# Local attention with keys on the partitions, rotary parts summed in their transposes, and a token shift by product, in the last stage of an eight-core kernel

## The chip, the cores and the metric

The program runs on the eight cores of one Trainium2 chip (two dies, cores 0 to 3 and 4 to 7). Each core works on its own two sequences. The metric is the time on the device in microseconds of the slowest core, median over timed runs. Beside it stands one profiled execution, of which the slowest core, core 3, has a trace; all times of engines come from there.

## What the reference computes

Two gated blocks of cross-attention with feed-forward, and last a small transformer of two layers on tokens of 128 numbers. Only that transformer concerns the change:

```python
def _layer(x, wqkv, qs, ksc, wo, lg, lb, w1, b1, w2, b2):
    h = shift_token(x)                       # channels 64 to 127 come from the token before
    q, k, v = split(h @ wqkv, 3)             # 8 heads of 64
    q = l2norm(q) * qs
    k = l2norm(k) * ksc
    q, k = rotary_xpos(q, k)
    o = local_attention(q, k, v)             # 8 * q k^T, a key is seen from i-64 to i, softmax
    x = x + o @ wo
    h = layernorm(shift_token(x)) * lg + lb
    a, g = split(h @ w1 + b1, 2)             # 341 each
    return x + (a * gelu(g)) @ w2 + b2
...
for l in range(2):
    x = _layer(x, wqkv[l], ...)
```

The reference's attention works in blocks of 64 queries that see their own block and the one before. The input is 16 sequences of 256 tokens, so a core has two sequences of two tiles of 128 tokens.

## The kernel before

The function `transformer` is stage four. Two sequences (0 and 1) go through it interleaved. The table `ORDER4`, written by hand for one layer and used for both, lists units such as `0.P.3`: sequence, kind, number. Every engine walks the same list and does its part of each unit it has one in; in what follows a unit is a word of that table. TensorE writes its units into four PSUM banks in rotation (`tr_work`) and the scores of each sequence into a pair of banks of its own (`tr_score`, 1024 columns). The function `reader` names for each kind the last engine operation that reads its bank; TensorE waits for the reader of the unit four fills back before it fills a bank.

The units of one layer and sequence, with the lines of the profile:

- A0 turns the token rows (L1854); ScalarE (L1945, L1946) and VectorE (L2032, L2033) copy high and low halves, one of them displaced by a token, into `t_hT_hi` and `t_hT_lo`.
- P, six of them, project queries, keys and values in three split products of 512 columns (L1860 to L1862). Of a query or key part ScalarE takes the rows (L1980) and their squares (L1984), GpSimd multiplies the rows by the first rotary table (`part_a`, L1818), VectorE the swapped halves by the second (`part_b`, L2041, L2042), reduces the squares to norms (L2046, L2052), adds the two parts (`tr_rotated_s`, L2049) and scales keys by their inverse norm (`k_unit`, L2056). GpSimd makes the inverse norms (L1822).
- TQ and TK turn queries and keys (L1870), ScalarE or VectorE copies them (L1986, L2059).
- S, three for each layer and sequence, has the scores with queries on the partitions: two products of the mask with the identity (L1879), then products of head pairs on the upper and lower 64 rows of the array (L1886). VectorE takes the row's top (L2067) and makes the bias (L2070). ScalarE's exponential (L1994) takes scale and bias for each head, since the query's inverse norm is in the scale, and sums the denominators as it goes: eight instructions for the first tile, eight for the two halves of the second.
- PT turns the weights (L1894, 96 in all), ScalarE or VectorE copies them (L1952). PV multiplies values, 64 columns a head (L1904, 96 products in all). VectorE divides by the denominators (L2082).
- OT turns the output (L1909), ScalarE copies it (L1999), WO projects it (L1929), VectorE adds it (L2086). C0, C1 and C2 are the transposes of the second token shift and the layer norm (L1913, L1916, L1920), F the first feed-forward product (L1924, L1925), F2 the second (L1934).

The wait for a bank is, in the code of before:

```python
what, j = u
if what == "PT":
    return q.e[f"pT_done{j % 2}"], FILLS4 * l + j // 2 + 1
```

## Time and profile before

| | us |
|---|---|
| timed runs, median (lowest to highest) | 513.11 (509.95 to 521.02) |
| profiled execution | 508.0 |
| its span, core 3 (all cores) | 506.2 (496.5 to 506.2) |
| TensorE busy in the span | 418.4 |
| VectorE, ScalarE, GpSimd busy | 328.4, 277.6, 140.2 |

Core 3 was granted a mean TensorE clock of 0.922, the other cores 0.912 to 0.931. A row of a group has the line, the engine (PE is TensorE, PEld its loads of the stationary side, DVE VectorE, ACT ScalarE, POOL GpSimd), the operation, what it writes and reads, and a count. "In brackets" after a row stands how long the engine was idle ahead of it and what it waited for. A busy PE is a PE with matmuls in flight, whose ends are modelled; the start of the next row is the safer reading of how long one took.

### The profile page before, as it was taken

The page shows a single profiled execution, that of the slowest core. Times are in us where ns is not written, and L with a number is a line of the kernel's source. Part 1 is how long each engine was busy: PE and PEld are TensorE (multiplying, and loading weights), DVE is VectorE, ACT ScalarE, POOL GpSimd, SP SyncE. Part 2 cuts the span into 40 slices and gives each one's busy share as a digit, 9 for nine tenths or more (in the row PEclk, how much of TensorE's full clock was granted, in tenths as well). Part 3 has the DMA queues.
Part 4 walks back from the last instruction along what each step waited for, and adds up shares of the span by engine and source line. Part 5 has one row for each costly group of instructions (what it writes and reads, how often), then busy time and mean ns, then how long its engine had stood idle before and what let it go on. Part 6 is the DMA issues. An engine that isn't in the chain of part 4 may idle for free. (4 is left out here: it accounts for less than half of the span.)

```text
span 506.2 us, 8734 instructions; the slowest of 8 cores (496.5 to 506.2 us)
## 1 busy us (share of the span) xinstructions
PE 418.4 (83%) x3211; PEld 291.3 (58%) x3211; DVE 328.4 (65%) x729; ACT 277.6 (55%) x532; POOL 140.2 (28%) x185
## 2 busy tenths in 40 slices
PE   8895999999899999579989858966359988378986
PEld 7333555554455543358878747954237776246875
DVE  4379678999799940365466565635976535995435
ACT  2362577878677889344343333435456745449543
POOL 3439626524320000140000140005762011780000
PEclk9798899999899999769999977996799999788999
DMA  5322525325212000195000000000000000000000
GB/s 93 91 45 53 87 65 122 78 55 126 61 18 58 2 3 1 51 280 150 24 1 2 0 1 1 2 1 0 0 1 1 1 2 1 0 0 1 2 1 22
DMA packets 20956, 19.02 MB, mean 38 GB/s; under 512 B 13199, under 2 KB 18376, under 8 KB 20914
## 3 DMA queue, kind: packets, MB, share of 16 engines
q1 hardware_dynamic: 17202, 12.06, 9.5%
q0 software_dynamic: 3712, 6.41, 6.1%
q8 instruction: 26, 0.43, 0.3%
q14 instruction: 16, 0.13, 0.1%
HBM read 11.84 MB, written 0.79 MB: 25 GB/s over the span
## 5 line engine op out<-in xcount | busy, mean ns | idle before, releaser
L906 DVE TENSOR_REDUCE a1m_maxima<-a1m_side 128x1 f32<-128x512 f32 (+1 forms) x208 | 126.0, 665 | 19.4 <-PE a1m_side L674 18.9
L848 ACT ACTIVATE a1m_probs<-a1m_score 128x1024 f32<-128x1024 f32 (+1 forms) x104 | 106.3, 1025 | 29.3 <-PE a1m_score L737 28.7
L674 PE MATMUL a1m_side<-a_k,a_q 64*128 64x512 f32 (+1 forms) x256 | 76.0, 419 | 4.0 <-DMA a_k<-a_k_lo 3.5
L737 PE MATMUL a1m_score<-a_q,a_k 64*128 64x256 f32 (+1 forms) x416 | 73.8, 311 | 0.0
L768 PE MATMUL a1m_o<-a1m_probs,a_v 128*9 128x256 f32 (+1 forms) x832 | 65.1, 385 | 2.8 <-ACT a1m_oT L855 1.3
L674 PEld LDWEIGHTS a1m_side<-a_k,a_q 64*128 64x128 f32 x256 | 39.2, 189 | 47.1 <-issue 23.7
L737 PEld LDWEIGHTS a1m_score<-a_q,a_k 64*128 64x128 f32 (+1 forms) x416 | 46.9, 183 | 7.9 <-issue 7.9
L1994 ACT ACTIVATE arena<-tr_score,tr_bias_s,tr_q_factor_s 128x128 f32<-128x128 f32 (+1 forms) x64 | 30.1, 496 | 3.3 <-DVE tr_bias_s L2070 3.2
L338 POOL DMA_DIRECT2D a_k<-a_k_hi x28 | 14.3, 519 | 60.3 <-ACT a1m_shift_rows L823 53.0
L1818 POOL TENSOR_TENSOR tr_part_a_s<-tr_qk_rows_s,t_rot_a 128x512 f32<-128x512 f32 x16 | 23.9, 1518 | 18.5 <-ACT tr_qk_rows_s L1980 15.5
L161 POOL MEMSET ln_power<- 128x4 f32 x4 | 0.4, 104 | 101.4 <-POOLq L91 101.3
L1183 ACT ACTIVATE m_silu<-ln_h 128x512 f32<-128x512 f32 (+1 forms) x24 | 14.4, 598 | 22.8 <-PE ln_h L1153 22.8
L768 PEld LDWEIGHTS a1m_o<-a1m_probs,a_v 128*9 128x9 f32 (+1 forms) x832 | 12.4, 88 | 20.4 <-ACT a1m_probs L848 6.0
L1904 PE MATMUL tr_work<-tr_v_s,tr_rotated_s 128*128 128x64 f32 x192 | 22.7, 275 | 1.5 <-ACT tr_rotated_s L1952 1.5
L1904 PEld LDWEIGHTS tr_work<-tr_v_s,tr_rotated_s 128*128 128x128 f32 x192 | 22.1, 192 | 2.4 <-issue 1.2
L1870 PE MATMUL tr_work<-identity,tr_rotated_s 128*128 128x128 f32 x32 | 5.9, 314 | 21.0 <-DVE tr_rotated_s L2049 21.0
L1196 DVE TENSOR_TENSOR m_hid<-m_silu,ln_h 128x512 f32<-128x512 f32 (+1 forms) x24 | 16.4, 684 | 9.5 <-PE ln_h L1153 8.9
L1165 PE MATMUL ln_y<-m_w3T,m_hid 128*128 128x128 f32 (+1 forms) x192 | 22.6, 274 | 0.0
L1165 PEld LDWEIGHTS ln_y<-m_w3T,m_hid 128*128 128x128 f32 (+1 forms) x192 | 22.1, 191 | 0.2
L1830 POOL TENSOR_TENSOR tr_rstd_s<-tr_var_s,t_minus_half 128x2 f32<-128x2 f32 x4 | 2.8, 696 | 66.6 <-DVE tr_var_s L2106 66.6
L1352 POOL MEMSET a_ctxT_hi<- 97x1 f32 x2 | 0.2, 100 | 67.5 <-POOLq L91 67.5
L2067 DVE TENSOR_REDUCE tr_neg_top_s<-tr_score 128x4 f32<-128x768 f32 (+1 forms) x12 | 12.5, 1045 | 9.6 <-PE tr_score L1886 9.6
(316 smaller groups left out, 934.0 us busy)
## 6 DMA issues: line engine op xcount, KB each, us to landing
arena<-in_L_ffn_W_dram POOLq DMA_DIRECT2D x16, 128.0 KB, 4.0
t_wqkv<-in_L_ffn_wqkv_dram SPq DMA_DIRECT2D x2, 768.0 KB
a_k<-a_k_hi SPq DMA_DIRECT2D x28, 50.0 KB
a_k<-a_k_hi POOLq DMA_DIRECT2D x28, 50.0 KB, 2.4
a_k<-a_k_lo POOLq DMA_DIRECT2D x28, 50.0 KB, 3.5
a_k<-a_k_lo SPq DMA_DIRECT2D x28, 50.0 KB
m_w<-in_L_ffn_W_dram SPq DMA_DIRECT2D x1, 1364.0 KB, 7.4
a_ctx<-in_ctx_dram SPq DMA_DIRECT2D x2, 576.0 KB
```

Of the source, the lines that this page charges most:

```text
L338: eng.dma_start(self.k4[slot][HALF * i + at:HALF * i + at + HD1, pair, :].bitcast(F32), src[row:row + HD1, :].bitcast(F32)).then_inc(self. ...
L674: mm = pe.matmul(side[bank][:, j * width:(j + 1) * width], q4[b][rows, h0 // 2 + p, qt * P:(qt + 1) * P], k4[n % SLOTS][rows, p, at:at + w ...
L737: return pe.matmul(score_ps[step % 2][0:n, cols], k4[g % SLOTS][rows, p, t * P:t * P + n], q4[b][rows, h0 // 2 + p, :], start=True, stop=True)
L768: mm = pe.matmul(o_ps[QUAD * j:QUAD * j + HD1 + 1, 0:S], v9[b][0:n, t, h0 + j, :], probs[step % NPB][0:n, at:at + S], start=(t == 0), stop ...
L848: act.activation(probs[step % NPB][0:n, :], score_ps[step % 2][0:n, :], ACT.Exp, scale=float(HD1) ** -0.5).then_inc(probs_done, 1)
L906: dve.tensor_reduce(to, from_, X, ALU.max).then_inc(max_done, 1)
L1165: mm = pe.matmul(y[e % 2][:, t * D:(t + 1) * D], hid[e % 2][0:h, c, t * P:(t + 1) * P], self.w3T[0:h, e, c, :], start=(c == 0), stop=(c == ...
L1183: act.activation(silu[u % 2][0:h, :], h1[u % 2][0:h, :], ACT.Silu).then_inc(self.silu_done, 1)
L1196: dve.tensor_tensor(hid[e % 2][0:h, c, :], silu[u % 2][0:h, :], h2[u % 2][0:h, :], ALU.mult).then_inc(self.hid_done, 1)
L1818: pool.tensor_tensor(by_head(q.part_a[j % 2]), by_head(q.qk_rows[j]), w.rot_a[l][:, t, part, :].unsqueeze(1).broadcast_to([P, H4, HD4]), A ...
L1904: mm = pe.matmul(to[:, h * HD4:(h + 1) * HD4], q.pT[f % 2][:, i * (j + 1) + kt, :], q.v[:, kt, h * HD4:(h + 1) * HD4], start=(kt == 0), st ...
L1994: ins = act.activation(q.probs[j][:, to:to + keys], q.score[:, at:at + keys], ACT.Exp, bias=q.bias[j][:, i:i + 1], scale=q.q_factor[:, t, ...
```

## The change

Stage four is written anew inside the same frame; the first three stages stay.

- Each kind of unit now has a name for each engine's part, so that an engine's part of a unit can stand elsewhere in the order than TensorE's (`ENGINE4`). `LAST_READER4` and `filled_banks` derive from the new table which bank a unit fills and whose reading frees it. There are still four work banks in rotation and one pair of score banks for each sequence.
- The token shift is a product: A multiplies the rows by the identity for the lower 64 channels and by `next_row`, the identity displaced by a token, for the upper. LH does the same with rows as output ahead of the layer norm.
- B reads the projection's PSUM bank for `part_b`, where before VectorE read the rows in SBUF.
- T turns and sums the rotary parts: for each of four groups of 128 columns one product of `part_a` and one of `part_b` with the identity into the same place.
- I spreads the inverse norms: for each head the column of 128 norms, broadcast to 64 stationary columns, times the identity, for even heads into partitions 0 to 63 and for odd ones into 64 to 127. ScalarE copies it (IC, L2008), and VectorE multiplies T's bank by it (TM, L2061) into `qT` and `kT`, both for queries and keys.
- S is kept as it was, but only VectorE's maximum (M, L2069) reads it. X makes the scores again with keys on the partitions, adds a turned mask, and adds the negative top of each row by eight products of a broadcast column with the identity. One exponential for a pair of banks (E, L2012) writes weights that need no turning.
- V multiplies them with values that carry a column of ones (65 columns a head), so that the denominators come out of the product; in the second tile a product with 128 and one with 64 stationary columns alternate. VectorE divides (ON, L2074, L2076).

The core of the diff (of the tables only a line):

```diff
+    1.A.0 0.A.0 1.AH.0 1.AL.0 0.AH.0 1.P.0 0.AL.0 0.P.0 1.C.0 1.P.1 0.C.0 1.B.0 1.R.0 0.P.1 1.Q.0 0.B.0 1.P.2 1.C.1 1.N.0 0.R.0 0.C.1 0.P.2 1.B.1
...
+ENGINE4 = {"PE": ("A", "P", "I", "T", "S", "X", "V", "OT", "WO", "LH", "C2", "F", "F2"),
+           "ACT": ("AH", "C", "Q", "IC", "E", "OC", "HC", "NC", "GL"),
+           "DVE": ("AL", "B", "N", "M", "TM", "ON", "WA", "ST", "XN", "H", "FA", "G"),
+           "POOL": ("R", "K", "RS")}
...
+LAST_READER4 = {"A": "AL", "P": "B", "I": "IC", "T": "TM", "OT": "OC", "WO": "WA", "LH": "HC", "C2": "NC", "F": "H", "F2": "FA",
+                "S": "M", "X": "E", "V": "ON"}
...
+def filled_banks(units):
+    work, score, fills = [], ([], []), {}
+    for what, j, l, i in units:
+        if what in ("S", "X", "V"):
+            before = score[i][-1:]
+            fills[what, j, l, i] = (len(score[i]), before[0] if before else None)
+            score[i].append((what, j, l))
+        elif what in ENGINE4["PE"]:
+            before = work[-4:-3]
+            fills[what, j, l, i] = (len(work), before[0] if before else None)
+            work.append((what, j, l, i))
+    return fills
...
+                elif what == "K":
+                    part = 1 - j
+                    pool.wait_ge(q.e["clamped"], 2 * l + j + 1)
+                    pool.tensor_tensor(q.inverse[:, part, :], q.norms[:, part, :], w.minus_half[:], ALU.pow).then_inc(q.e["inverse_done"], 1)
                 elif what == "RS":
...
+            def scores_of(to, per, lhs, rhs, width, last):
+                for c in per:
+                    for half in range(2):
+                        r, at = HD4 * half, half * BANK + (c - per[0]) * width
+                        mm = pe.matmul(to[:, at:at + width], lhs[0][r:r + HD4, c, lhs[1]], rhs[0][r:r + HD4, c, rhs[1]],
+                                       start=False, stop=last and c == per[-1], skip_group_check=True)
+                return mm
+            def masked(to, mask, width):
+                for half in range(2):
+                    pe.matmul(to[:, half * BANK:half * BANK + width], w.ident16[:], mask, start=True, stop=False, skip_group_check=True)
...
+                if what in ("S", "X", "V"):
+                    to = q.score
+                    if before:
+                        pe.wait_ge(*emptied(*before, q))
+                else:
+                    to = bank(what, j, l, q)
+                    if before:
+                        pe.wait_ge(*emptied(*before[0:3], seqs[before[3]]))
...
-                        mm = pe.transpose(to[:, t * P:(t + 1) * P], q.x[:, t, :], k.ident[:])
+                        pe.matmul(to[low, t * P:(t + 1) * P], q.x[:, t, low], ident, start=True, stop=True)
+                    pe.matmul(to[high, 0:S], q.x[:, 0, high], next_row[:], start=True, stop=False, skip_group_check=True)
+                    mm = pe.matmul(to[high, P:S], q.x[:, 1, high], next_row[:, 0:P], start=False, stop=True, skip_group_check=True)
                 elif what == "P":
...
-                elif what in ("TQ", "TK"):
-                    if what == "TQ":
-                        pe.wait_ge(q.e["rotated_done"], 4 * l + TB + j + 1)
-                    else:
-                        pe.wait_ge(q.e["k_unit_done"], TB * l + j + 1)
-                    src = q.rotated[TB + j] if what == "TQ" else q.k_unit[j]
-                    for p in range(HP):
-                        mm = pe.transpose(to[:, p * P:(p + 1) * P], src[:, p * P:(p + 1) * P], k.ident[:])
+                elif what == "I":
+                    part, t = PARTS4[j]
+                    pe.wait_ge(q.e["inverse_done"], 2 * l + j // TB + 1)
+                    for h in range(H4):
+                        r, c, at = HD4 * (h % 2), h // 2, t * H4 + h
+                        mm = pe.matmul(to[r:r + HD4, c * P:(c + 1) * P], q.inverse[:, part, at:at + 1].broadcast_to([P, HD4]), ident,
+                                       start=True, stop=True)
+                elif what == "T":
+                    pe.wait_ge(q.e["part_a_done"], 4 * l + j + 1)
+                    pe.wait_ge(*finished("B", j, l, q))
+                    for c in range(HP):
+                        at = slice(c * P, (c + 1) * P)
+                        pe.matmul(to[:, at], q.part_a[j][:, at], ident, start=True, stop=False)
+                        mm = pe.matmul(to[:, at], q.part_b[j][:, at], ident, start=False, stop=True)
...
+                    masked(to, w.mask[:, t, 0:per * keys], per * keys)
+                    pairs = range(HP) if j == 0 else range(HP // 2 * (j - 1), HP // 2 * j)
+                    mm = scores_of(to, pairs, (q.qT, slice(t * P, (t + 1) * P)), (q.kT, slice(first, first + keys)), keys, True)
+                elif what == "X":
+                    t = min(j, 1)
+                    n = WINDOW if j == 2 else P
+                    masked(to, (w.mask_earlier if j == 2 else w.mask_turned)[:], HP * n)
+                    kt = 0 if j == 2 else t
+                    scores_of(to, range(HP), (q.kT, slice(kt * P, (kt + 1) * P)), (q.qT, slice(t * P, t * P + n)), n, False)
+                    pe.wait_ge(q.e["top_done"], FILLS4 * l + (FILLS4 if t else 1))
+                    for c in range(HP):
+                        for half in range(2):
+                            h, at = 2 * c + half, half * BANK + c * n
+                            mm = pe.matmul(to[:, at:at + n], q.neg_top[t][:, h:h + 1].broadcast_to([P, P]), k.ident[:, 0:n],
+                                           start=False, stop=c == HP - 1, skip_group_check=True)
+                elif what == "V":
+                    pe.wait_ge(*finished("C", 4 + j, l, q))
+                    pe.wait_ge(*finished("E", 2 if j else 0, l, q))
                     for half in range(2):
-                        pe.matmul(q.score[:, half * BANK:half * BANK + per * keys], ident16[:], mask[:, t, 0:per * keys], start=True, stop=False,
-                                  skip_group_check=True)
-                    for i in range(per):
-                        for half in range(2):
-                            at = q.score[:, half * BANK:(half + 1) * BANK]
...
-                            for kt in range(j + 1):
-                                mm = pe.matmul(to[:, h * HD4:(h + 1) * HD4], q.pT[f % 2][:, i * (j + 1) + kt, :],
-                                               q.v[:, kt, h * HD4:(h + 1) * HD4], start=(kt == 0), stop=(kt == j))
+                        for c in range(HP):
+                            h, at = 2 * c + half, half * BANK + c * HD4W
+                            mm = pe.matmul(to[:, at:at + HD4W], q.pT[j][:, half, c, :], q.v[:, j, h, :], start=True, stop=j == 0, skip_group_check=True)
+                            if j:
+                                mm = pe.matmul(to[0:WINDOW, at:at + HD4W], q.pT[2][:, half, c, :], q.v[:, 0, h, :], start=False, stop=True,
+                                               skip_group_check=True)
...
+                    pe.wait_ge(*finished("WA", 1, l, q))
                     for t in range(TB):
-                        mm = pe.transpose(to[:, t * P:(t + 1) * P], q.x[:, t, :], k.ident[:])
-                elif what == "C1":
-                    pe.wait_ge(q.e["h2T_done"], l + 1)
-                    mm = pe.transpose(to[:, 0:P], q.h2T[:, j * P:(j + 1) * P], k.ident[:])
+                        at = t * D
+                        pe.matmul(to[:, at:at + D // 2], ident, q.x[:, t, low], start=True, stop=True)
+                        mm = pe.matmul(to[:, at + D // 2:at + D], next_row[:, 0:P], q.x[:, t, high], start=True, stop=t == 0, skip_group_check=True)
+                        if t:
+                            mm = pe.matmul(to[:, at + D // 2:at + D], next_row[:, P:2 * P], q.x[:, 0, high], start=False, stop=True,
+                                           skip_group_check=True)
                 elif what == "C2":
...
-                        ins = act.activation(q.probs[j][:, to:to + keys], q.score[:, at:at + keys], ACT.Exp,
-                                             bias=q.bias[j][:, i:i + 1], scale=q.q_factor[:, t, h:h + 1],
-                                             accum_out=q.den[:, t, h:h + 1])
-                    ins.then_inc(q.e["exp_done"], 1)
...
+                    n = WINDOW if j == 2 else P
+                    act.activation(q.pT[j].rearrange("p f c q -> p f (c q)"),
+                                   q.score[:].rearrange("p (f r) -> p f r", f=2)[:, :, 0:HP * n], ACT.Exp).then_inc(q.e["exp_done"], 1)
...
+                elif what == "TM":
+                    part, t = PARTS4[j]
+                    dve.wait_ge(*full("T", j, l, q))
+                    dve.wait_ge(*finished("IC", j, l, q))
+                    dve.tensor_tensor((q.qT, q.kT)[part][:, :, t * P:(t + 1) * P], bank("T", j, l, q)[:].rearrange("p (c q) -> p c q", q=P),
+                                      q.spread[j % 2][:].rearrange("p (c q) -> p c q", q=P), ALU.mult).then_inc(q.e["turned_done"], 1)
```

Where instructions stand now, at three places of the first layer. The names ending in s0 and s1 belong to sequence 0 and 1.

TensorE among the last projections of sequence 1, before:

```order
L1862 MATMUL tr_work<-t_wqkv_hi,t_hT_hi 128x512
L1870 MATMUL tr_work<-identity,tr_k_unit_s 128x128 x4
L1860 MATMUL tr_work<-t_wqkv_hi,t_hT_lo 128x512
L1861 MATMUL tr_work<-t_wqkv_lo,t_hT_hi 128x512
L1862 MATMUL tr_work<-t_wqkv_hi,t_hT_hi 128x512
L1870 MATMUL tr_work<-identity,tr_rotated_s 128x128 x4
L1879 MATMUL tr_score<-t_mask,t_ident 128x512 x2
L1886 MATMUL tr_score<-tr_kT_s,tr_qT_s 128x128 x8
```

TensorE behind the projections, after, with buffer numbers:

```order
L1918 MATMUL tr_work1<-identity,tr_part_b3_s0 128x128
L1875 MATMUL tr_score0<-t_mask,t_ident16 128x512 x2
L1868 MATMUL tr_score0<-tr_kT_s0,tr_qT_s0 128x128 x8
L1910 MATMUL tr_work2<-identity,tr_inverse_s1 64x128 x8
L1875 MATMUL tr_score0<-t_mask,t_ident16 128x384 x2
L1868 MATMUL tr_score0<-tr_kT_s0,tr_qT_s0 128x192 x4
L1910 MATMUL tr_work3<-identity,tr_inverse_s1 64x128 x8
L1917 MATMUL tr_work0<-identity,tr_part_a2_s1 128x128
L1918 MATMUL tr_work0<-identity,tr_part_b2_s1 128x128
```

Between projections stood four transposes of rotated rows or scaled keys; now the projections are through, and sums of eight products (L1917, L1918) and spreads of the norms (L1910) stand around the scores.

TensorE in the attention, before:

```order
L1879 MATMUL tr_score<-t_mask,t_ident 128x512 x2
L1886 MATMUL tr_score<-tr_kT_s,tr_qT_s 128x128 x8
L1894 MATMUL tr_work<-identity,arena 128x128 x12
L1909 MATMUL tr_work<-identity,tr_squares_s 128x128 x4
L1870 MATMUL tr_work<-identity,tr_k_unit_s 128x128 x4
L1904 MATMUL tr_work<-tr_v_s,tr_rotated_s 128x64 x16
L1879 MATMUL tr_score<-t_mask,t_ident 128x384 x2
L1886 MATMUL tr_score<-tr_kT_s,tr_qT_s 128x192 x4
L1909 MATMUL tr_work<-identity,tr_squares_s 128x128 x4
L1894 MATMUL tr_work<-identity,arena 128x128 x4
L1929 MATMUL tr_work<-t_wo,tr_part_a_s 128x128 x8
L1913 MATMUL tr_work<-identity,x_tokens 128x128 x2
```

TensorE in the attention, after, with buffer numbers:

```order
L1875 MATMUL tr_score0<-t_mask_earlier_keys,t_ident16 128x256 x2
L1868 MATMUL tr_score0<-tr_qT_s0,tr_kT_s0 128x64 x8
L1936 MATMUL tr_score0<-identity,tr_neg_top1_s0 128x64 x8
L1951 MATMUL tr_work2<-identity,tr_squares0_s1 128x128 x4
L1875 MATMUL tr_score1<-t_mask,t_ident16 128x384 x2
L1868 MATMUL tr_score1<-tr_kT_s1,tr_qT_s1 128x192 x4
L1944 MATMUL tr_score0<-tr_v_and_one_s0,arena 128x65 x8
L1955 MATMUL tr_work3<-t_wo0,tr_part_a0_s1 128x128 x4
L1875 MATMUL tr_score1<-t_mask,t_ident16 128x384 x2
L1868 MATMUL tr_score1<-tr_kT_s1,tr_qT_s1 128x192 x4
L1944 MATMUL tr_score0<-tr_v_and_one_s0,arena 128x65
L1946 MATMUL tr_score0<-tr_v_and_one_s0,arena 64x65
```

Ahead of the values stood up to twelve transposes of weights (L1894); now the turned scores with the tops (L1936) stand there, and the values of the second tile alternate two widths (L1944, L1946).

ScalarE over the same time, before:

```order
L1986 COPY tr_qT_s<-tr_work 128x4x128
L1977 COPY tr_v_s<-tr_work 128x512
L1994 ACTIVATE arena,tr_den_s<-tr_score,tr_bias_s,tr_q_factor_s 128x128 x8
L1986 COPY tr_qT_s<-tr_work 128x4x128
L1977 COPY tr_v_s<-tr_work 128x512
L1952 COPY tr_rotated_s<-tr_work 128x512
L1994 ACTIVATE arena,tr_den_s<-tr_score,tr_bias_s,tr_q_factor_s 128x192 x8
L1986 COPY tr_qT_s<-tr_work 128x4x128
```

ScalarE over the same time, after:

```order
L2008 COPY tr_spread_s<-tr_work 128x512
L2003 ACTIVATE tr_squares_s<-tr_rows_s 128x512
L1996 COPY tr_v_and_one_s<-tr_work 128x8x64
L2008 COPY tr_spread_s<-tr_work 128x512 x3
L1996 COPY tr_v_and_one_s<-tr_work 128x8x64
L2008 COPY tr_spread_s<-tr_work 128x512 x4
L2012 ACTIVATE arena<-tr_score 128x1024 x3
L2012 ACTIVATE arena<-tr_score 128x512
```

The exponential in eight pieces with scale, bias and sum (L1994) is one of 1024 columns (L2012); before it stand the copies of the spread norms (L2008).

## Rows read from the trace of the kernel before

**Rows 1.** Stage four whole: its window, busy us of each engine, PEclk, DMA share.

```profile
core 3: us, PE busy (x) PEld busy (x) DVE busy (x) ACT busy (x) POOL busy (x), PEclk, DMA share, GB/s
344.76:503.93 159.17, 118.47 (x800) 95.59 (x800) 103.72 (x222) 87.91 (x239) 53.22 (x36) 0.92 0.01 2
```

**Rows 2.** TensorE's longest wait in stage four: us in total, times, longest.

```profile
PE tr_work L1870 <- DVE tr_rotated_s L2049: 21.0, 5, 8.5
```

**Rows 3.** Groups of stage four by form: count, busy us, mean ns, idle before.

```profile
L1904 PE MATMUL tr_work<-tr_v_s,tr_rotated_s 128*128 128x64 f32 x192 | 22.7, 275 | 1.5 <-ACT tr_rotated_s L1952 1.5
...
L1994 ACT ACTIVATE arena<-tr_score,tr_bias_s,tr_q_factor_s 128x192 f32<-128x192 f32 x32 | 16.0, 519 | 2.8 <-DVE tr_bias_s L2070 2.7
L2049 DVE TENSOR_TENSOR tr_rotated_s<-tr_part_a_s,tr_part_b_s 128x512 f32<-128x512 f32 x16 | 14.4, 899 | 0.0
...
L1894 PE MATMUL tr_work<-identity,arena 128*128 128x128 f32 x96 | 13.9, 283 | 4.7 <-ACT arena L1994 4.7
```

**Rows 4.** Chain that ended last: start us, us, engine, tile, line, instructions.

```profile
395.97 1.80 PE tr_work L1929 x16
...
420.08 0.43 PE tr_work L1925 x2
...
476.56 3.52 PE tr_work L1904 x32
```

**Rows 5.** TensorE's order of time, attention, layer one: start us, us.

```profile
383.79 0.92 PE L1886 MATMUL tr_score<-tr_kT_s,tr_qT_s 64*128 64x192 f32 x8
384.64 0.66 PE L1894 MATMUL tr_work<-identity,arena 128*128 128x128 f32 x4
385.13 0.60 PE L1870 MATMUL tr_work<-identity,tr_rotated_s 128*128 128x128 f32 x4
385.57 0.59 PE L1879 MATMUL tr_score<-t_mask,t_ident 128*128 128x512 bf16 x2
386.09 1.16 PE L1886 MATMUL tr_score<-tr_kT_s,tr_qT_s 64*128 64x128 f32 x16
387.19 0.66 PE L1894 MATMUL tr_work<-identity,arena 128*128 128x128 f32 x4
```

**Rows 6.** TensorE's order of time, stage one: start us, us.

```profile
150.49 0.62 PE L768 MATMUL a1m_o<-a1m_probs,a_v 128*9 128x256 f32 x8
151.04 0.50 PE L674 MATMUL a1m_side<-a_k,a_q 64*128 64x512 f32 x1
```

**Rows 7.** TensorE's order of time, a projection, layer one.

```profile
352.04 0.39 PE L1860 MATMUL tr_work<-t_wqkv_hi,t_hT_lo 128*128 128x512 f32 x1
...
352.73 0.39 PE L1860 MATMUL tr_work<-t_wqkv_hi,t_hT_lo 128*128 128x512 f32 x1
```

**Rows 8.** Order of time at the start of stage four.

```profile
344.76 1.09 PE L1854 MATMUL tr_work<-identity,x_tokens 128*128 128x128 f32 x4 [6.18 <-PEq L104]
...
347.60 0.79 PE L1860 MATMUL tr_work<-t_wqkv_hi,t_hT_lo 128*128 128x512 f32 x1 [1.75 <-DVE t_hT_lo L2033]
```

**Rows 9.** VectorE's order of time beside GpSimd's products.

```profile
354.81 1.48 DVE L2042 TENSOR_TENSOR tr_part_b_s<-tr_qk_rows_s,t_rot_b 128x256 f32<-128x256 f32 x1
...
357.62 0.41 DVE L2042 TENSOR_TENSOR tr_part_b_s<-tr_qk_rows_s,t_rot_b 128x256 f32<-128x256 f32 x1
357.95 0.41 DVE L2041 TENSOR_TENSOR tr_part_b_s<-tr_qk_rows_s,t_rot_b 128x256 f32<-128x256 f32 x1
```

**Rows 10.** GpSimd over the same time.

```profile
350.02 7.39 POOL L1818 TENSOR_TENSOR tr_part_a_s<-tr_qk_rows_s,t_rot_a 128x512 f32<-128x512 f32 x5 [4.39 <-ACT tr_qk_rows_s L1980]
```

**Rows 11.** A window in which TensorE is never idle long, columns as in Rows 1.

```profile
468.00:488.00 20.00, 19.38 (x172) 18.08 (x168) 8.18 (x17) 9.44 (x28) 0.00 (x0) 1.00 0.01 2
```

**Rows 12.** Windows at the start and around the feed-forward parts, columns as in Rows 1.

```profile
344.76:353.86 9.10, 7.35 (x24) 5.75 (x25) 5.64 (x9) 5.88 (x12) 4.71 (x7) 0.66 0.00 0
408.00:427.90 19.90, 16.27 (x99) 12.82 (x98) 9.52 (x37) 9.70 (x21) 1.39 (x2) 1.00 0.00 0
486.00:504.00 18.00, 14.13 (x90) 11.43 (x89) 9.56 (x37) 8.06 (x18) 1.39 (x2) 1.00 0.03 8
```

473 lines of the change are left out of this document (195 added, 278 removed).

## The prediction

> **What bounds the kernel now.** The change touches stage four alone, so I read the page first for where that stage lies and then went into its window. It runs from TensorE's first instruction at 344.76 us to VectorE's last at 503.93 us, 159.2 us of a span of 506.2 [rows 1]. The reader should see there that no engine fills it: TensorE is busy 118.5 us at a mean granted clock of 0.92, VectorE 103.7, ScalarE 87.9, GpSimd 53.2. Then the waits: TensorE waits most for the sum of the two rotary parts, 21.0 us in 5 waits [rows 2]. Then the chain that ended last: in the projections it goes through VectorE, in attention almost wholly through TensorE. So before the change the stage is bound by VectorE for about a third of its length and by TensorE for the rest, and what the change does to TensorE's work has to be counted product by product.
>
> **TensorE's price list.** The groups of instructions give the key [rows 3]: L1904 issues 96 f32 products in the code and the profile has 192 instructions; L1894 issues 96 transposes and the profile has 96. An f32 product is two instructions, a transpose is one. Both keep the same pace: eight transposes start at 384.64 and the next unit at 385.57, 0.116 each [rows 5], 16 instructions of L1929 in 1.80 us and 32 of L1904 in 3.52 us, 0.110 to 0.113 us each, and the latter are only 64 columns wide, so a narrow moving side doesn't make them cheaper [rows 4]. I take 0.112. At 256 columns it is 0.215 (two in 0.43) [rows 4]. A projection of three split products takes 0.69 us (352.04 to 352.73) [rows 7]. Scores of head pairs on the two row halves go faster: 16 instructions of 128 columns from 386.09 to 387.19, 1.10 us, and 8 of 192 columns from 383.79 to 384.64, 0.85 us; two mask products of 512 columns take 0.52 (385.57 to 386.09) [rows 5].
>
> By this list the work before is: values 192, transposes of weights 96, of q and k 64, output 64, second feed-forward product 48, transposes of o 32 and of x, h and xn 32, which is 528 instructions at 0.112 or 59.1 us; 24 projections 16.6; 48 instructions of 256 columns 10.3; 4 score fills of 0.52 + 1.10 and 8 of 0.39 (masks by their width) + 0.85 make 16.4. Sum 102.4 us. The stage takes 159.2, so 56.8 us are waits, half clock and latencies.
>
> **The change on TensorE, part by part.** It keeps output, F2, OT and C2 (152 instructions, 17.0 us), projections (16.6), F (10.3) and S (16.4): 60.3 us. It removes 42.1. It adds:
> - T, the summed transposes: 16 units of 8 products with the identity, 16 instructions each, 256 x 0.112 = 28.7 us where 64 transposes cost 7.2. The rotary add of VectorE (16 times, 14.4 us) [rows 3] goes for it.
> - I, the spread of the inverse norms: 16 units of 8 products, 64 columns of stationary side, alternately into partitions 0 and 64. No row of stage four shows this form. The nearest are the row-half pairs, 16 instructions in 1.10 us [rows 5], and in stage one four narrow column groups, 8 instructions of 256 columns in 0.55 us (150.49 to 151.04) [rows 6], where one after the other they would take 1.72. Column groups thus do run side by side. I take 1.10 a unit, 17.6 us. The ends: 0.86 (a perfect pair) and 1.8 (no overlap), so 13.8 to 28.8.
> - X, the scores with keys on the partitions: 12 units. Their scores at 1.10 give 13.2, their masks 8 x 0.52 + 4 x 0.26 = 5.2, and the subtraction of the row's top, 8 products with a broadcast column, 192 x 0.112 = 21.5. Together 39.9 us, where the 96 transposes of the weights cost 10.8.
> - V: 4 units of 8 products (7.2 us) and 4 units in which a full product and one of 64 stationary columns alternate. The full ones are 1.8 us, the narrow ones 0.9 at the pace of half the columns or 1.8 at that of L1904. By [rows 5] a group of row-half products carries a fixed part: 1.10 against 0.86 for ideal pairs, 0.85 against 0.64, so 0.21 to 0.24 us where the array changes its division. These units change it 16 times each. With nothing for that a unit is 2.7 us, with 0.24 each 6.5; I take 5.5, since no row shows such changes hidden. That is 22.0, and the ends are 10.8 and 26.0.
> - A and LH, the token shift by product: A is 4 instructions of 64 x 128 and a pair of 256 and of 128 columns, 1.07 us, 4.3 for four; LH 40 x 0.112 = 4.5. The transposes and half copies they replace cost TensorE 2.7.
>
> The fixed part is also what a rule of the Trainium skill says, TensorEngine Tiling (Array Packing), section Tiling Modes: changing the division of the array drains the engine. It speaks against this form of V, and by it every change is paid. Without it the sum would be 11 us lower.
>
> The additions are 28.7 + 17.6 + 39.9 + 29.2 + 4.3 + 4.5 = 124.2, so TensorE's work becomes 60.3 + 124.2 = 184.5 us at the full clock. That alone is 25.3 us longer than the whole stage was.
>
> **What lies beside it.** The relief elsewhere is real. 64 exponentials (32 of them 16.0 us) with their accumulator reads become 12, and VectorE loses the add (14.4), its half of the copies of turned weights, the scaling of k and the bias, and gains no group as large [rows 3]. By such groups I estimate VectorE's work at about 75 us and ScalarE's at about 60. The products of the rotary part b now read a PSUM bank: before, such an instruction took up to 1.48 us beside GpSimd's products and has one after it at 0.33 later where GpSimd is through [rows 9, 10]. The Trainium skill (SBUF — State Buffer, Who interferes with whom) ties that block to two SBUF inputs, and one is now in PSUM; by it the block goes, and if it stayed VectorE would have up to 11 us more. None of this shortens the stage, as all of it lies under a longer TensorE.
>
> What TensorE still waits for I put at 27 us, with ends of 15 and 45. Start: from the first turned tile to the first projection it was 2.84 us (344.76 to 347.60) [rows 8]; the two A units ahead of it are now five times as long, and the granted clock is low there, as it was in that window before (0.66 up to 353.86) [rows 12]: 5. Projections: VectorE needs 2 x 0.33 + 0.60 us for each of 8 parts and 0.8 for the low halves, 10.9 against 8.3 of TensorE: 5 for two layers. Feed-forward: TensorE is idle 3.6 and 3.9 us in its windows [rows 12], that chain is the same, and with latencies I take 12. Attention: S, the top, X, exponential, V share one pair of banks in each sequence; walking the new order, the other sequence nearly always fills the gap, 5. The clock: the densest stretch is granted 1.00 with TensorE busy 19.38 of 20 us [rows 11], so I add nothing.
>
> **Sum.** 184.5 + 27 = 212 us against 159.2: 53 us more. The profiled execution took 508.0 us with a span of 506.2, and gives 561; the three timed runs have their median 1% higher, at 513.1, and give 566. I say 563.
>
> **Rivals.**
> - Packed better. Narrow products pair perfectly (I 13.8), changes of division are free (V 11.2 less), and TensorE waits only 15 us. 27 less: about 536. For it: the new order puts the other sequence's work into each gap. Against: the fixed part of [rows 5].
> - The waits come back. TensorE waits as it does now, 56.8 us, because every fill of a score bank needs its reader first (top, exponential, division), and work banks are held until VectorE is through. 30 more: about 593. For it: the 21.0 us of [rows 2] are such a wait, and the new chain has 16 hops a sequence and layer. Against: TensorE has twice the work to put between.
> - Not slower. The products with the identity go at the pace of transposes, one instruction instead of two: T 14.4 less, the tops 10.8, I 8.8, A and LH 4.4, together 38.4, and the stage takes 173, still 14 longer. Only with the packed rival as well (V 11.2, waits 12 and 2 of I less) does the stage fall to 148 and the kernel to about 500, and it decides once TensorE's work and waits together are under 159. Against it: every f32 product that isn't a transpose shows two instructions [rows 3, 4].
> - The relief carries further than I think, and VectorE's and ScalarE's shorter hops remove all waits. That is bounded by 184.5 us of TensorE, 25 more than now, and so lies inside the first rival.
>
> **Chances.** My forecast 0.65 (548 to 578), packed 0.16, waits back 0.13, identity products cheap 0.06. Under 2% can't be told from no change in this kernel. Faster by over 2% needs both halves of the third rival: 0.02; within 2%: 0.04; slower: 0.94. The range holds the forecast and most of its neighbours, 538 to 590.
>
> **What would show it.** Right: in stage four TensorE busy over 85% of about 210 us at a clock near 1.00; T units 1.8 us from start to start, tops 1.8, I about 1.1; VectorE waiting for TensorE nearly everywhere, and under 80 us busy; no 1.48 us instructions of part b. Wrong: T units of 0.9; V units of 2.7 or of 6.5; I units of 1.8; TensorE idle over 50 us before X or S; a stage under 190 or over 240 us.

## The result, and the profile after

The changed kernel takes 569.88 us (median of four runs, 564.54 to 573.81) against 514.29: a ratio of 1.111, 95% interval 1.092 to 1.129, slower. (Ratios are taken from undisturbed executions and lengths of the stage from undisturbed cores, since in some executions, of before as of the others, some cores are granted less clock, 0.81 through most of this stage in five of the traces used below.) The forecast was 563, with a range of 538 to 590. The profiled execution took 567.9 us with a span of 566.1 on its slowest core, number 6 (core 3 before).

Stage four's window there, and three stretches in it, with the columns of [rows 1]:

```profile
350.00:563.84 213.84, 199.75 (x1599) 166.46 (x1608) 74.73 (x178) 59.44 (x103) 45.91 (x28) 0.93 0.01 2
415.00:435.00 20.00, 19.60 (x161) 16.35 (x158) 2.44 (x5) 2.59 (x4) 0.00 (x0) 0.99 0.00 1
435.00:447.00 12.00, 10.01 (x40) 8.61 (x40) 4.83 (x25) 2.97 (x5) 1.39 (x2) 0.50 0.00 0
541.00:554.00 13.00, 11.01 (x41) 9.46 (x42) 5.23 (x26) 3.44 (x6) 1.39 (x2) 0.50 0.00 1
```

The stage takes 213.8 us, where it took 159.2, with TensorE busy 199.75 us, VectorE 74.7 and ScalarE 59.4. The third number from the end is the granted clock: it is 0.50, the lower of TensorE's two levels, through the two stretches at 435 and 541 us, right behind the second tiles' values of each layer. The other cores show the same: between 395 and 550 us their clocks and core 6's fall to 0.50 twenty times in all, and each fall begins inside a unit of a second tile's values or within about 1.5 us behind it. In [rows 11, 12] no window of the attention or of the feed-forward parts had this. The kernel before had falls too, but behind idle stretches: the first window of [rows 12] is one, and this is another, in the projections of layer two (core 3):

```profile
438.00:444.00 6.00, 3.32 (x10) 2.86 (x11) 6.00 (x14) 2.47 (x5) 5.74 (x3) 0.50 0.00 0
440.68 1.09 PE L1870 MATMUL tr_work<-identity,tr_rotated_s 128*128 128x128 f32 x4 [8.53 <-DVE tr_rotated_s L2049]
```

TensorE had waited 8.53 us there. Ahead of the fall at 435 us in the changed kernel it was busy 19.60 of 20 us. The span is 59.9 us longer; the 5.2 beyond the stage's 54.7 are core 6 arriving late: its stage begins at 350.00, core 3's began at 344.76.

To compare many cores and kernels I use one length from here on: from the stage's first projection product to its last operation, on each core. It was 156.4 us before (156.3 to 157.3 over the eight cores) and is 211.1 after (209.3 to 216.6), 54.7 more.

TensorE's order of time, answering to [rows 5]:

```profile
363.85 1.09 PE L1910 MATMUL tr_work<-identity,tr_inverse_s 128*64 128x128 f32 x16 [0.68 <-DVE tr_part_b_s L2048]
364.88 0.49 PE L1917 MATMUL tr_work<-identity,tr_part_a_s 128*128 128x128 f32 x2
365.20 0.39 PE L1918 MATMUL tr_work<-identity,tr_part_b_s 128*128 128x128 f32 x2
...
366.86 1.09 PE L1910 MATMUL tr_work<-identity,tr_inverse_s 128*64 128x128 f32 x16
...
390.96 2.05 PE L1936 MATMUL tr_score<-identity,tr_neg_top_s 128*128 128x128 f32 x16
392.85 0.59 PE L1875 MATMUL tr_score<-t_mask,t_ident 128*128 128x512 bf16 x2
...
404.64 1.90 PE L1944 MATMUL tr_score<-tr_v_and_one_s,arena 128*128 128x65 f32 x16
406.38 0.38 PE L1875 MATMUL tr_score<-t_mask_earlier_keys,t_ident 128*128 128x256 bf16 x2
...
415.33 0.43 PE L1944 MATMUL tr_score<-tr_v_and_one_s,arena 128*128 128x65 f32 x2
415.69 0.33 PE L1946 MATMUL tr_score<-tr_v_and_one_s,arena 128*64 128x65 f32 x2
415.95 0.43 PE L1944 MATMUL tr_score<-tr_v_and_one_s,arena 128*128 128x65 f32 x2
...
430.16 0.33 PE L1944 MATMUL tr_score<-tr_v_and_one_s,arena 128*128 128x65 f32 x2
...
434.80 0.48 PE L1946 MATMUL tr_score<-tr_v_and_one_s,arena 128*64 128x65 f32 x2
435.21 0.69 PE L1960 MATMUL tr_work<-x_tokens,identity 128*128 128x64 f32 x2
435.69 0.64 PE L1961 MATMUL tr_work<-x_tokens,t_next_row 128*128 128x64 f32 x2
```

The start of the next row tells the length. I is 1.03 us (363.85 to 364.88), and T 1.98 where I stands on both sides (364.88 to 366.86); over the sixteen units of T it is 1.81 to 2.11, 1.96 in the mean. The first pair behind I takes 0.32 (364.88 to 365.20) where the later ones take 0.22. The eight tops take 1.89, the values of a first tile 1.74. In the second tile a full product and a narrow one, two instructions each, take 0.62 (415.33 to 415.95), and the unit of eight such pairs 5.05 (430.16 to 435.21). The last rows are the second token shift: 0.48 (435.21 to 435.69) for a product that takes 0.27 there at full clock, as the first experiment will show.

What TensorE still waits for longest in this stage, and VectorE's part b, against 1.48 us in [rows 9]:

```profile
PE tr_work L1972 <- ACT tr_hnT_s L2022: 3.0, 4, 0.7
```

```profile
L2047 DVE TENSOR_TENSOR tr_part_b_s<-tr_work,t_rot_b 128x256 f32<-128x256 f32 x16 | 6.7, 416 | 2.9 <-ACT tr_rows_s L1998 2.7
...
L2048 DVE TENSOR_TENSOR tr_part_b_s<-tr_work,t_rot_b 128x256 f32<-128x256 f32 x16 | 6.6, 411 | 0.0
```

No wait of TensorE within the stage adds up to more than 3.0 us, and no instruction of part b took over 0.43. In all TensorE is idle 14.1 us of the stage (213.84 less 199.75).

### The profile page after: what moved, and what is told of

It reads as the page before. It is cut to its first block and busy times, and to the rows that moved or that the text cites. A ratio compares the mean times of both kernels' runs of the same rounds, so it can differ in the third digit from the quotient of the medians.

```text
span 566.1 us, 10083 instructions; the slowest of 8 cores (558.2 to 566.1 us)
## 1 busy us (share of the span) xinstructions
PE 510.1 (90%) x4010; PEld 367.6 (65%) x4019; DVE 299.3 (53%) x685; ACT 249.1 (44%) x396; POOL 135.2 (24%) x176
## 5 line engine op out<-in xcount | busy, mean ns | idle before, releaser
L674 PE MATMUL a1m_side<-a_k,a_q 64*128 64x512 f32 (+1 forms) x256 | 78.3, 440 | 0.9 <-DMA a_k<-a_k_lo 0.8
L2012 ACT ACTIVATE arena<-tr_score 128x1024 f32<-128x1024 f32 (+1 forms) x12 | 10.6, 882 | 61.8 <-PE tr_score L1936 61.8
L338 POOL DMA_DIRECT2D a_k<-a_k_hi x28 | 14.4, 520 | 64.2 <-ACT a1m_shift_rows L823 57.4
L1917 PE MATMUL tr_work<-identity,tr_part_a_s 128*128 128x128 f32 x128 | 26.1, 286 | 0.9 <-DVE tr_part_b_s L2048 0.9
L1918 PE MATMUL tr_work<-identity,tr_part_b_s 128*128 128x128 f32 x128 | 24.8, 275 | 0.0
L1845 POOL TENSOR_TENSOR tr_part_a_s<-tr_rows_s,t_rot_a 128x512 f32<-128x512 f32 x16 | 20.3, 1286 | 18.3 <-ACT tr_rows_s L1998 18.3
L1936 PE MATMUL tr_score<-identity,tr_neg_top_s 128*128 128x128 f32 (+1 forms) x192 | 24.4, 280 | 0.0
L1183 ACT ACTIVATE m_silu<-ln_h 128x512 f32<-128x512 f32 (+1 forms) x24 | 14.4, 598 | 22.7 <-PE ln_h L1153 22.7
L1850 POOL TENSOR_TENSOR tr_inverse_s<-tr_norms_s,t_minus_half 128x16 f32<-128x16 f32 x8 | 23.2, 2902 | 2.1 <-DVE tr_norms_s L2055 1.8
L1936 PEld LDWEIGHTS tr_score<-identity,tr_neg_top_s 128*128 128x128 f32 x192 | 22.3, 190 | 1.2
L2008 ACT COPY tr_spread_s<-tr_work 128x512 f32<-128x512 f32 x16 | 9.4, 586 | 30.7 <-PE tr_work L1910 30.7
```

What stands on the lines that cost most here:

```text
L674: mm = pe.matmul(side[bank][:, j * width:(j + 1) * width], q4[b][rows, h0 // 2 + p, qt * P:(qt + 1) * P], k4[n % SLOTS][rows, p, at:at + w ...
L1845: pool.tensor_tensor(by_head(q.part_a[j]), by_head(q.rows[j]), w.rot_a[l][:, t, part, :].unsqueeze(1).broadcast_to([P, H4, HD4]), ALU.mult ...
L1850: pool.tensor_tensor(q.inverse[:, part, :], q.norms[:, part, :], w.minus_half[:], ALU.pow).then_inc(q.e["inverse_done"], 1)
L1917: pe.matmul(to[:, at], q.part_a[j][:, at], ident, start=True, stop=False)
L1918: mm = pe.matmul(to[:, at], q.part_b[j][:, at], ident, start=False, stop=True)
L1936: mm = pe.matmul(to[:, at:at + n], q.neg_top[t][:, h:h + 1].broadcast_to([P, P]), k.ident[:, 0:n], start=False, stop=c == HP - 1, skip_gro ...
```

## The experiments

Theories: **work**, TensorE's own instructions are the stage's length, and what is taken off them shortens it nearly by itself; **chain**, the hops through the engines set it, and TensorE merely fills. Beside them stands the question of what the alternate widths and the clock cost. All lengths of the stage are medians over cores; where too few executions could be compared, there is no ratio.

| kernel | stage four, us | whole, ratio to before |
|---|---|---|
| before | 156.4 | 1 |
| after | 211.1 | 1.111 (1.092 to 1.129) |
| v_grouped | 193.7 | 1.065 (1.056 to 1.073) |
| v_zeroed | 195 | |
| v_wide | 196.3 | |
| i_apart | 217.3 | |
| tops16 | 195.8 | 1.075 (1.064 to 1.086) |
| t_added | 203.4 | 1.087 (1.077 to 1.097) |
| rows_scaled | 207.3 | 1.119 (1.089 to 1.149) |
| both | 177.9 | |
| combo | 169 | |
| before_psum | 150.2 | 0.993 (0.987 to 0.999) |
| before_scratch | 147.1 | 0.978 (0.969 to 0.987) |

**Values grouped by width (v_grouped).**

```diff
                     for half in range(2):
                         for c in range(HP):
                             ... full product of pT[j], start=True
-                            if j:
-                                ... narrow product of pT[2] into the same place
+                    if j:
+                        for half in range(2):
+                            for c in range(HP):
+                                ... narrow product of pT[2] into the same place
```

> Only the order of products within the values' unit of the second tile changes: first the eight with 128 stationary columns, then the eight with 64. Measure: stage four from its first projection to its end, median of the eight cores, 211.1 us in the changed kernel and 156.4 before. If a change of the array's division costs time (my price in the sum: 0.24 us each, measured 0.62 us per pair of products where two full ones would take 0.44), the unit goes from 5.2 us to 2.7 to 3.5 and the four units give back 7 to 10 us. Rival 1, the narrow form itself is what is dear: no more than 1 us comes back. Rival 2, on the clock: the clock falls to 0.50 for about 12 us right behind these units. If the alternation is what lets it fall, that stretch runs at full clock as well and the stage ends at 190 to 197; if it isn't, at 201 to 204.

In this kernel the first 64 queries of the second tile lose their own tile's share of values in most heads; the instructions are the same. (By the Trainium skill, Advanced Engine Details and Errata, PSUM Accumulation, a product that starts a sum clears the marks of its whole bank, so that a narrow product overwrites where another product has started a sum in the bank since; no time here shows it.) TensorE at the end of layer one, and two windows, core 3, the second over nearly the whole stage:

```profile
418.05 1.90 PE L1944 MATMUL tr_score<-tr_v_and_one_s,arena 128*128 128x65 f32 x16
419.88 1.15 PE L1949 MATMUL tr_score<-tr_v_and_one_s,arena 128*64 128x65 f32 x16
420.95 0.43 PE L1963 MATMUL tr_work<-x_tokens,identity 128*128 128x64 f32 x2
421.22 0.39 PE L1964 MATMUL tr_work<-x_tokens,t_next_row 128*128 128x64 f32 x2
```

```profile
420.00:440.00 20.00, 16.65 (x119) 13.70 (x119) 9.05 (x37) 7.22 (x14) 1.39 (x2) 1.00 0.00 1
338.00:530.00 192.00, 178.78 (x1586) 150.76 (x1587) 73.04 (x174) 58.88 (x102) 46.21 (x31) 0.99 0.00 1
```

The unit is 2.90 us (418.05 to 420.95) where it was 5.05; four give 8.6. The first product of the token shift behind it takes 0.27 us where it took 0.48, full clock, and the stage's mean clock is 0.99 where it was 0.93 (0.97 to 1.00 over the cores, where it was 0.91 to 0.95). The stage is 17.4 us shorter, so nearly 9 us are left for the clock; that share is a difference, not a reading of its own. Both the price of the alternation and the clock's fall behind it are shown. Not every fall went: in the feed-forward parts the clock of core 4 is at 0.50 for 6.5 us from 425.0, and cores 1, 5 and 7 have stretches of 3 to 3.5 us. The eight narrow products take 1.07 together, 0.067 an instruction against 0.11 of a full one.

**The same with nothing lost (v_zeroed).** Two products of zeros open the banks, then all sixteen add up:

```diff
+                        for half in range(2):
+                            pe.matmul(to[:, half * BANK:half * BANK + HP * HD4W], w.zero16[:, 0:P], w.zero16[:, 0:HP * HD4W], start=True, stop=False)
```

> The grouped values with all their sums: two bf16 products of zeros open the banks of the second tile's values, then the eight full products, then the eight narrow ones, all adding up. It costs the zeros, two products of 260 columns, 0.3 us a unit and 1.2 in all, over the grouped kernel's 193.7: 194 to 196, at full clock behind the values.

The stage takes 194.1 to 195.7 us on six cores, as expected, at a mean clock of 0.99.

**Alternation at one width (v_wide).** The narrow product is issued with 128 stationary columns, so that the array keeps its division (and some sums use a neighbouring head's weights):

```diff
-    pe.matmul(to[0:WINDOW, at:at + HD4W], q.pT[2][:, half, c, :], q.v[:, 0, h, :], ...)
+    pe.matmul(to[:, at:at + HD4W], q.pT[2].rearrange("p f c q -> p (f c q)")[:, n:n + P], q.v[:, 0, h, :], ...)
```

> The second tile's values keep their alternate order, but the product of 64 stationary columns is issued with 128 (the weights of two neighbouring heads), so that the array is never divided anew; by this the values of earlier keys are summed from the wrong weights for the later queries. If the dear thing is the change of the array's division, the unit of 5.2 us becomes 16 times 0.22, 3.5 us, and the clock behind it stays whole: stage 193 to 197. If it is the alternation of sources or of sums in one bank, the unit stays above 4.5 us and the clock falls: 208 to 213.

Core 2, the later unit in layer one:

```profile
421.96 0.33 PE L1944 MATMUL tr_score<-tr_v_and_one_s,arena 128*128 128x65 f32 x2
422.13 0.39 PE L1947 MATMUL tr_score<-tr_v_and_one_s,arena 128*128 128x65 f32 x2
...
425.25 0.39 PE L1947 MATMUL tr_score<-tr_v_and_one_s,arena 128*128 128x65 f32 x2
425.48 0.39 PE L1961 MATMUL tr_work<-x_tokens,identity 128*128 128x64 f32 x2
```

It is 0.17 to 0.23 us from each product to the next and 3.52 for the unit (421.96 to 425.48), and from 412 to 448 us this core's clock is 1.00. The stage is 14.8 us shorter: some 6 for four units, which leaves 9 for the clock. It is the change of the array's division that costs, not the order of sums. Sixteen wide products are 0.6 us dearer than eight wide and eight narrow in groups (2.90), and 1.5 cheaper than eight and eight in turn (5.05). In turn there are 14 changes more than in groups: (5.05 - 2.90) / 14 is 0.15 us a change.

**Norms not in pairs (i_apart).**

```diff
-                    for h in range(H4):
+                    for h in (0, 2, 4, 6, 1, 3, 5, 7):
```

> The spread of the inverse norms is issued as four products into partitions 0 to 63 and then four into 64 to 127, instead of alternately. If neighbours in the two column halves run side by side, as I took it, a unit of 1.03 us becomes 1.8 and the stage 11 to 13 us longer (222 to 224). If they don't run side by side and a product of 64 stationary columns is simply cheaper, nothing changes.

```profile
364.91 1.58 PE L1910 MATMUL tr_work<-identity,tr_inverse_s 128*64 128x128 f32 x16
366.42 0.49 PE L1917 MATMUL tr_work<-identity,tr_part_a_s 128*128 128x128 f32 x2
```

A unit is 1.51 us against 1.03 and the stage 6.2 longer, half of what I expected. Neighbours in the two column halves do run side by side, but a narrow product is also cheaper by itself, as v_grouped's 0.067 says. (The Trainium skill, TensorE: Matmul & The Clock Gate, section LDWEIGHTS, has a load of the stationary side take time by its columns; the trace agrees that fewer columns load faster, 0.14 us for 64 and 0.19 for 128 in the units of values.)

**Tops in bf16 (tops16).**

```diff
-                self.neg_top = [sb(f"neg_top{t}", [P, H4]) for t in range(TB)]
+                self.neg_top = [sb(f"neg_top{t}", [P, H4], BF16) for t in range(TB)]
-    q.neg_top[t][:, h:h + 1].broadcast_to([P, P]), k.ident[:, 0:n],
+    q.neg_top[t][:, h:h + 1].broadcast_to([P, P]), w.ident16[:, 0:n],
```

> The negative row tops are rounded to bf16 and subtracted by bf16 products with the bf16 identity; a softmax doesn't change by what is subtracted as long as all of a row has the same. 192 instructions on f32 columns become 96 on bf16. By TensorE's work: 12 units of 1.86 us become units of 0.5 to 0.9 (128 columns at the pace at which the masks' 512 columns go in 0.26 would be 0.07 each, a load of the stationary side may hold them to 0.1), so 11 to 16 us less, stage 195 to 200. By the chain account under 5 us.

```profile
388.46 1.16 PE L1868 MATMUL tr_score<-tr_qT_s,tr_kT_s 64*128 64x128 f32 x16
389.56 0.62 PE L1936 MATMUL tr_score<-t_ident,tr_neg_top_s 128*128 128x128 bf16 x8
390.01 0.59 PE L1875 MATMUL tr_score<-t_mask,t_ident 128*128 128x512 bf16 x2
```

Eight tops take 0.45 us (389.56 to 390.01) and the 64-column ones 0.24, so 8 times 1.44 and 4 times 1.6, 17.9 us, left TensorE. The stage gave back 15.3, and TensorE's idle time stayed at 13 us on most cores. That is the work theory: nearly all came through. The mean clock went from 0.94 to 0.92 (medians of the cores), which may hold the missing 2.6.

**Parts added on VectorE (t_added).**

```diff
+                elif what == "AD":
+                    dve.tensor_tensor(q.part_b[j][:], q.part_a[j][:], q.part_b[j][:], ALU.add).then_inc(q.e["added"], 1)
...
-                        pe.matmul(to[:, at], q.part_a[j][:, at], ident, start=True, stop=False)
-                        mm = pe.matmul(to[:, at], q.part_b[j][:, at], ident, start=False, stop=True)
+                        mm = pe.transpose(to[:, at], q.part_b[j][:, at], ident)
```

> The two rotary parts are added by VectorE again (16 additions of 512 columns) and turned by four transposes a unit, where the changed kernel sums them by eight products. Everything else stays. By the account that TensorE's own work sets the stage: a unit of 1.98 us becomes one of about 0.55, 16 times 1.43 is 23 us less on TensorE, and the additions (0.68 us and more each) stand partly on the path in the projections, 2 to 5 us: the stage takes 190 to 195. The rival, that the chain through the engines sets it and TensorE's time is only filling: TensorE waits for VectorE's sum again, and no more than 8 us comes back, 203 or more.

Core 2's stage, and TensorE's longest new wait:

```profile
364.60:563.90 199.30, 172.80 (x1392) 139.28 (x1400) 85.22 (x193) 59.04 (x102) 47.96 (x28) 0.95 0.01 2
```

```profile
PE tr_work L1916 <- DVE tr_part_b_s L2050: 13.4, 13, 3.3
```

TensorE's busy time, 195 to 197 us on cores 0 and 6 of the changed kernel, is 172.8, and 13.4 us come back as a wait for the sum. The stage is 7.7 shorter on the median core and 11.8 on this one. By the median the chain's answer came out, 203.4 us and no more than 8 back, and the forecast of 190 to 195 missed. The chain is not the whole of it: 23 us of TensorE's work went, and what ate two thirds of that was a wait which the changed kernel did not have. The summed transposes cost 23 us of TensorE and remove some 12 of waits.

**The whole old path (rows_scaled).** As t_added, and VectorE multiplies the rows by the inverse norms, ScalarE copies the turned bank; I, IC and TM's product go:

```diff
+                    dve.tensor_tensor(by_head(q.part_b[j]), by_head(q.part_b[j]),
+                                      q.inverse[:, part, t * H4:(t + 1) * H4].unsqueeze(2).broadcast_to([P, H4, HD4]), ALU.mult)
```

> The path of queries and keys to their turned form is the old one again: VectorE adds the parts and multiplies the rows by the inverse norms, TensorE turns them by four transposes, ScalarE copies them. Sum by product, spread of the norms and the product on the turned side are gone. TensorE loses 16 times 1.43 and 16 times 1.03, 39 us; VectorE gains 16 times 0.73 and loses nothing (a product for a product). In the kernel that only added on VectorE TensorE waited 13.4 us for the sum, and here it waits for a longer chain with the inverse norms of GpSimd in it: 15 to 22 us back. Stage 187 to 195 by the account of work; by the chain account over 200.

Core 0, whole stage and two windows, one behind the alternate values and one in the projections of layer two, and the wait:

```profile
345.10:552.50 207.40, 172.81 (x1137) 138.81 (x1144) 86.09 (x193) 58.59 (x102) 47.94 (x28) 0.83 0.01 1
425.10:435.10 10.00, 8.01 (x34) 7.00 (x34) 3.85 (x22) 1.98 (x5) 0.82 (x2) 0.50 0.00 0
465.10:475.10 10.00, 5.64 (x24) 3.76 (x27) 6.42 (x10) 3.62 (x7) 8.42 (x5) 0.65 0.00 0
```

```profile
PE tr_work L1914 <- DVE tr_part_b_s L2052: 21.1, 10, 4.1
```

The account of work missed by 12 us, and the chain's "over 200" came out. 39 us of full-clock work are gone, but busy time is down only by 22 (195 on that core in the changed kernel), since the mean clock is 0.83, not 0.95. The waits of 21.1 us lie in the projections, where windows of ten microseconds are granted 0.50 to 0.80, and behind the alternate values it is 0.50 again (425.1 to 435.1). Idle time grew from 14.3 to 34.6. That the gaps lower the clock in the projections is how the windows look; it wasn't tested apart.

**Together (both: v_zeroed and tops16; combo: these and rows_scaled).**

> The changed kernel with grouped values behind zeros and bf16 tops, its sums by product and spread norms kept. The parts alone gave 15.6 (195.5) and 15.3 (195.8) of 211.1. If they add up: 180. If the tops' relief was partly the clock: 182 to 186.

> All three together: values grouped behind zeros, tops in bf16, rows scaled on VectorE. If the parts add up: 211 less 16 (values and clock), less 15 (tops), less 16 to 24 (path of queries and keys) is 156 to 164, the length of before. If what was hidden under TensorE comes out, each part gives back only half of it and the stage takes 175 to 185.

The first gives 177.7 to 178.0 on four cores: the parts add up and 2 us more. The second gives 169, between the two answers that were expected, where the parts as measured would make 176; its mean clock is 0.90 on core 1, where rows_scaled alone had 0.83. Even so it stays 13 us behind the old stage.

**Part b from PSUM, in the kernel before (before_psum, timed again as before_psum5).**

```diff
+            if what == "P" and PARTS4[j][0] < 2:
+                return q.e["part_b_done"], 4 * l + j + 1
...
-                    rows, to = by_head(q.qk_rows[i]), by_head(q.part_b[i % 2])
+                    rows, to = by_head(src), by_head(q.part_b[i % 2])
```

> The kernel before with one part of the change alone: part b of the rotary reads the projection's PSUM bank, not the rows in SBUF, and the bank is free when both have read it. In the changed kernel none of these instructions took over 0.43 us, before some took 1.5 beside GpSimd's, and their sum fell from 21.6 to 13.3 us. If that is the PSUM source, part b loses 8 us here too, and as VectorE sets the pace in the projections, 4 to 8 us of stage four's 156.4 go (148 to 152), with the additions of 0.9 us still slow. Rival: the bank is held longer and TensorE's next projection waits for it, so that nothing is gained (155 to 159).

> The kernel before with part b read from PSUM, timed again: its stage four was 150.2 us against 156.4 on all eight cores, so the whole should be 6 us or 1.2% shorter, a ratio of 0.985 to 0.992. If the bank's later release cost something elsewhere, 1.00.

VectorE's groups in the stage, core 1, and the spread of one of them (least, median, longest ns):

```profile
L2051 DVE TENSOR_TENSOR tr_rotated_s<-tr_part_a_s,tr_part_b_s 128x512 f32<-128x512 f32 x16 | 17.3, 1083 | 0.2 <-POOL tr_part_a_s L1820 0.2
...
L2043 DVE TENSOR_TENSOR tr_part_b_s<-tr_work,t_rot_b 128x256 f32<-128x256 f32 x16 | 6.6, 411 | 1.5 <-ACT tr_qk_rows_s L1982 1.5
L2044 DVE TENSOR_TENSOR tr_part_b_s<-tr_work,t_rot_b 128x256 f32<-128x256 f32 x16 | 6.5, 407 | 0.0
```

```profile
L2051 DVE TENSOR_TENSOR tr_rotated_s<-tr_part_a_s,tr_part_b_s x16: 673/690/1705, 350.5 to 443.9; 128x512 f32<-128x512 f32 x16
```

Part b falls from 21.6 to 13.1 us of VectorE, the addition rises from 14.4 to 17.3, with single ones of 1.7 us (1.5 before): part of the block moved to the next instruction that reads two SBUF operands beside GpSimd. The stage is 6.2 us shorter, which would make a ratio of 0.988; the timed one, 0.993, lies just outside the 0.985 to 0.992 expected and has 0.988 in its interval. It is a gain of under 2%.

**And the sum from PSUM (before_scratch).** As before_psum, and part b goes into the score banks, idle during the projections:

```diff
+                self.part_b = [score[i][:, j * BANK:(j + 1) * BANK] for j in range(2)]
...
+                    if j == 0:
+                        pe.wait_ge(q.e["rotated_done"], 4 * l + 4)
```

> As the last one, and part b is also written into the idle score banks in PSUM, so that the addition of the parts (1.08 us each beside GpSimd, 17.3 in all) reads one operand there. If two SBUF operands are what lets GpSimd hold VectorE up, the addition takes 0.65 to 0.7, 6 us of VectorE less, and the stage 145 to 148. The first scores then wait for the last addition. If that wait is on the path, the stage stays at 150 or gets longer.

```profile
L2054 DVE TENSOR_TENSOR tr_rotated_s<-tr_part_a_s,tr_score x16: 669/671/689, 352.9 to 445.7; 128x512 f32<-128x512 f32 x16
```

No addition takes over 0.69 us, 10.8 in all, and the stage is 147.1 us. The whole is 2.2% shorter than before. The interval, 0.969 to 0.987, lies below 1, so this version beats both kernels, but whether by 2% stays open: the ratio rests on two of its six executions. The fall of the additions agrees with the Trainium skill, SBUF — State Buffer, Who interferes with whom: an instruction of VectorE with two SBUF inputs contends with one of GpSimd that reads SBUF, one with a single SBUF input does not.

## Why the prediction was right, and where it was not

- **The bound.** Right: TensorE's own work is longer than the old stage, and tops16 and v_grouped show that removing it shortens the stage. The chain theory fell in the attention, as the 15.3 of 17.9 us show. In the projections it held: of 23 us that t_added took off TensorE 7.7 came through, and of 39 in rows_scaled 3.8.
- **T and the tops.** 1.80 and 1.8 a unit were forecast; 1.96 in the mean and up to 1.89 came. About 3.5 us too little in all. For T the part left out is the change of division to and from the I units, 0.10 us each.
- **I.** 1.10 forecast, 1.03 measured. The right number for half the reason: narrow products are cheap as well as paired.
- **V's second tile.** 5.5 forecast, 5.05 measured. A unit has 15 changes, not 16, and the fixed part is 0.15 us a change, not the 0.24 that I took as its upper value. That the price is the change of division was argued then; v_wide shows it.
- **Waits of 27 us.** The term was twice too large: 14.1. At the start, where I put 5 us, TensorE waits for nothing between its first product at 350.00 and the first projection; in the attention it waits for nearly nothing, 0.24 us at a time, where I put 5; and in the feed-forward parts and projections less than the 12 and 5.
- **The clock.** The step that failed: "so I add nothing". I read the densest stretch of before, which is granted 1.00, and took it for all dense stretches. The engine was busy 19.6 of 20 us ahead of the fall too, but with changes of division. Twice 10 to 11 busy us at 0.50 are 10.5 us on core 6; in v_grouped 8.8 of the 17.4 us given back on the median core are not the units' own.
- **The sum.** Work of 184.5 was 199.75 busy us, 10.5 of it the clock; waits of 27 were 14. The rest of the work's miss, 4.7 us, is not assigned term by term, as T and the tops came out dearer and I and V cheaper. The two misses, 15 up and 13 down, cancel to 2 us: 212 forecast, 213.8 measured. The total was right by more than its terms deserved.
- **Relief.** VectorE 75 forecast and 74.7 measured, ScalarE 60 and 59.4, part b without its 1.48 us. But "None of this shortens the stage" hid an asymmetry: taking the products away again gives only a third of their time back (t_added) or a tenth (rows_scaled), since the waits for VectorE return and, in rows_scaled, the mean clock is 0.83.
- **Rivals.** Packed better was right on the waits (it said 15, and 14.1 came) but not on the work: V's unit is 5.05, not 2.7, I is 1.03, not 0.86, and the clock took 10.5. The waits did not come back, 14.1 against 56.8. Identity products at a transpose's pace: no, T is 1.96, not 0.9.

Not tried: the token shift by product, the new order apart from the new work, and the low clock of the gaps apart from the waits.

## What to carry to other kernels

Before VectorE's work is moved to TensorE as f32 products with an identity, count them at two instructions each against the waits that they remove. The stage grew by 54.7 us here; of that 15.3 came back with the tops in bf16, 16 with the values grouped behind zeros and 7.7 without the summed transposes. The part of the change worth having, one operand from PSUM, cost no product at all. Group products by the width of their stationary side, and where a subtraction need only be the same for a whole row, make it in bf16. When a sum comes out right, check its terms: here the clock and the waits had only cancelled.

## What the runs showed of the hardware

- TensorE's clock fell to 0.50 behind units in which the engine showed hardly any idle time (19.60 of 20 us busy) but changed its array's division 15 times in 5.05 us; with the same products grouped, or all of one width, it stayed at 1.00 there.
- A change of division costs 0.15 us in these units and 0.10 from a unit of I to one of T; an f32 instruction with 64 stationary columns 0.067 us, with 128 0.11, a bf16 one with 128 columns 0.056.
- Beside GpSimd the block moves: one operand of part b from PSUM took it from part b (from 1.5 us at most to 0.43) and left the addition with up to 1.7; both cured, neither has it.
